# Four mixing and expert layers on one core: a unit of side work over two tiles, and row numbers and sums of the last layer regrouped

## The chip, the cores and the metric

The kernel runs on one core of a Trainium2 chip. The metric is the device time of one execution in microseconds (us). Five engines run side by side, each with its own queue of instructions in program order: TensorE (PE, matmuls; PEld is its weight load), VectorE (DVE), ScalarE (ACT), GpSimd (POOL) and SyncE (SP, here it only issues DMAs). They meet at semaphores. DMAs are issued from the queues of SP, ACT and POOL and are moved by 16 DMA engines.

## The reference

Four layers on x of 4 x 512 tokens with 512 channels. Each layer first mixes along the sequence, then routes tokens to experts, and adds the result to x. The mixing has the same form in each layer, and apart from `sigmoid(r)` it depends on the side input f and on the layer's constants alone, not on x:

```
ek  = exp(min(f, 30));   ekv = ek * f
nf, df = scan forward of (ekv, ek);   nb, db = scan backward        # a = a * decay + ekv_t
euk = exp(min(u + f, 30))
num = nf + nb - ekv + euk * f
den = df + db - ek + euk
out = sigmoid(x) * (num / max(den, 1e-8)) * (0.8 + 0.2 * tf)
```

```
x = x + L0_ffn(mix0(x))    # 16 experts of 512 x 384, 4 of them for each token, and one shared
x = x + L1_ffn(mix1(x))    # 64 experts of 512 x 192, 8 for each token, bfloat16
x = x + L2_ffn(mix2(x))    # a dense layer in emulated float8
x = x + L3_ffn(mix3(x))    # 64 experts of 512 x 192, 8 for each token, at most 64 tokens each
```

## The kernel before

The program is a row of stages with a barrier between any two: unpacking of layer 0's weights, `mix0`, `route0`, `send0`, `tiles0`, `fetch0`, `mix1`, `route1`, `send1`, `tiles1`, `chain`, `tiles3`. `tiles_stage` is the expert layer: tokens lie sorted by expert in HBM (`x_rows`), and a tile is up to 128 rows (64 in `tiles3`) of one expert. For a tile SP loads the expert's weights (`wgu`, `wd`, rings of four) and the rows (`xg`); PE turns the rows (`ps_x`, L1432), multiplies by gate and up weights (`ps_g`, `ps_u`, L1444), turns the middle (`ps_m`, L1453) and multiplies by the down weights (`ps_y`, L1462); ACT copies out of PSUM (`keep_x` L1486, `keep_mid` L1504) and applies the gate (L1498); DVE makes `mid` (L1539) and copies `y` out (L1550, in `tiles3` L1547); POOL sends `y` off. All engines walk the same steps: in step t, PE turns the rows of tile t+1, does gate and up of tile t, turns the middle of t-2 and does down of t-3; DVE does `mid` of t and `y` of t-3; POOL sends `y` of t-3.

**`tiles0`** has 97 tiles. Beside its first 64 tiles the class `Ratios` computes the mixing ratio (num/den times factor) of layers 1 to 3: 16 chunks of columns (c, held in buffer h), three layers each, so 48 units. A unit m is: on DVE a clip (L1720), four scans (L1752, L1753), then max, reciprocal and the final product (L1735, L1737, L1742); on ACT an exponential (L1770 for the unit, L1767 for the next one) and the store of the result; on POOL one product (L1799) and four sums (L1795, `nf+=nb`, `df+=db`, `nf+=euv`, `df+=eu`). `ring_steps` calls it once for each tile: of four tiles (j = 0 to 3) the first three each start a unit, and the last three each finish the unit of the tile before (`vector`: wait for POOL's sums, L1735 to L1742, then the scans of the next unit). The fourth prepares the next chunk (L1713, L1808). The other 33 tiles have no side work.

**`tiles3`** has 64 tiles of 64 rows. Its output rows are added to `out_rows` in HBM by an indirect DMA that accumulates (`add`, L1398). Since two experts may hold the same token, an addition waits until the one before it has landed (`after(pool, summed, 16 * d.n)`). In step t POOL does `facts(t)`, which copies the row numbers and the shares of tile t out of `xg` (L1391, L1392) and itself waits for addition t-4, and then `add(t-3)`. SP loads `xg` of tile t after `facts(t-4)` (L1360), with `wd` (L1371) and `wgu` (L1357) behind it in its queue.

**`chain`** is the float8 layer, token tile by token tile, and it routes for layer 3. At its start SP blanks `x_rows` (L882, 9.4 MB) and 64 spare rows of `out_rows` (L883); POOL waits for both (`filled`) in step 2, ahead of its first scatter (L921). It also writes x as it stands to `out_rows` (L893), to which `tiles3` adds.

**`mix1`** (`apply_stage`) loads 4 MB of ratios in four DMAs (L1822) and multiplies each part on DVE (L1836).

## Time and profile before

| | us |
|---|---|
| median of 3 runs (4017.82 to 4031.26) | 4028.63 |
| the profiled execution, whole | 4027.86 |
| its span, first to last instruction | 4026.1 |
| PE busy | 2099.5 (52%) |
| DVE busy | 2276.1 (57%) |
| POOL busy | 1718.1 (43%) |
| ACT busy | 1065.4 (26%) |
| granted TensorE clock, mean over the span | 0.816 of full |

The stages are strictly one after another, so a busy share of the whole span says little. `tiles0` runs from about 779 to 1835 us, `chain` from 2869 to 3494 us and `tiles3` from 3501 us to the end. Each is read by itself, in windows.

### The profile page before, as it was taken

What the parts mean: (1) busy time and instruction counts of PE and PEld (TensorE: products, weight loads), DVE (VectorE), ACT (ScalarE), POOL (GpSimd) and SP (SyncE); (2) the same over time, 40 slices, a digit from 0 to 9 for tenths busy, and PEclk for the clock granted to TensorE, in tenths of its full rate; (3) what the DMA queues carried; (4) which work ended last, traced back from release to release, by engine and by line L of the source; (5) the groups of instructions that cost most, each with busy time, mean ns of one, the idle gap of its engine ahead of it and who ended that gap; (6) DMA issues with size and microseconds to landing.
All of it is one profiled execution on the core that took longest, in us unless ns stands there. A gap on an engine that the chain in (4) does not pass through costs nothing. (4 is left out here: it accounts for less than half of the span.)

```text
span 4026.1 us, 45043 instructions
## 1 busy us (share of the span) xinstructions
PE 2099.5 (52%) x8359; PEld 1104.5 (27%) x8360; DVE 2276.1 (57%) x3312; ACT 1065.4 (26%) x1937; POOL 1718.1 (43%) x1938
## 2 busy tenths in 40 slices
PE   0000012288788789992321157777344445387776
PEld 0000002144444445551111033333222223232222
DVE  6568873177777774114576467887577777311111
ACT  0010000143433432110101056666344444211110
POOL 0005542544444442005327546665667776322222
PEclk9999995599888989996655589999766666688888
DMA  8786766523232333215743255545642221276654
GB/s 213 172 181 136 152 171 266 195 84 115 91 120 94 120 107 133 70 57 143 252 174 119 84 184 180 166 153 164 164 124 76 69 55 29 62 211 180 183 175 125
DMA packets 229969, 558.46 MB, mean 139 GB/s; under 512 B 75261, under 2 KB 100478, under 8 KB 222596
## 3 DMA queue, kind: packets, MB, share of 16 engines
q1 hardware_dynamic: 144868, 317.70, 25.1%
q0 software_dynamic: 60976, 187.20, 15.9%
q10 hardware_dynamic: 24048, 52.70, 5.5%
q8 instruction: 28, 0.46, 0.0%
q14 instruction: 49, 0.40, 0.0%
HBM read 636.95 MB, written 289.52 MB: 230 GB/s over the span
## 5 line engine op out<-in xcount | busy, mean ns | idle before, releaser
L1444 PE MATMUL tiles_ps_g<-tiles_wgu,tiles_xgT 128*128 (+1 forms) x2056 | 722.3, 494 | 5.0 <-DVE tiles_mid L1539 2.2
L1462 PE MATMUL tiles_ps_y<-tiles_wd,tiles_midT 128*128 (+2 forms) x1222 | 509.7, 534 | 5.5
L1444 PEld LDWEIGHTS tiles_ps_g<-tiles_wgu,tiles_xgT 128*128 128x128 f32 (+2 forms) x2056 | 322.7, 164 | 254.9 <-issue 167.2
L1795 POOL TENSOR_TENSOR all_hT<-all_hT 128x512 f32<-128x512 f32 x192 | 245.6, 1300 | 304.9 <-DVE all_hT L1753 301.1
L1486 ACT ACTIVATE tiles_xgT<-tiles_ps_x 128x512 bf16<-128x512 bf16 (+2 forms) x353 | 196.7, 557 | 555.3 <-PE tiles_ps_x L1432 544.7
L1412 POOL DMA_DIRECT2D l_y_rows<-tiles_y x289 | 168.5, 583 | 366.9 <-DVE tiles_y L1550 347.2
L732 POOL DMA_INDIRECT l_x_rows<-send_rows,send_picked x208 | 212.8, 1023 | 140.5 <-DVE send_picked L700 77.4
L1444 PE MATMUL tiles_ps_u<-tiles_wgu,tiles_xgT 128*128 x776 | 266.4, 486 | 0.0
L1536 DVE RECIPROCAL tiles_den<-tiles_den 128x192 bf16<-128x192 bf16 x192 | 259.8, 1353 | 6.6
L1432 PE MATMUL tiles_ps_x<-all_ident,tiles_xg 128*128 128x128 f32 (+1 forms) x644 | 101.1, 287 | 307.6 <-DMA tiles_xg<-l_x_rows 167.1
L1539 DVE TENSOR_TENSOR tiles_mid<-tiles_sil,tiles_ps_g 64x192 f32<-64x192 f32 x64 | 22.2, 346 | 356.3 <-ACT tiles_sil L1498 341.1
L1462 PEld LDWEIGHTS tiles_ps_y<-tiles_wd,tiles_midT 128*128 128x128 f32 (+2 forms) x1222 | 170.0, 150 | 172.5 <-issue 148.6
L503 PE MATMUL route_ps_lgT<-all_hT,route_gw 128*16 (+3 forms) x64 | 37.1, 734 | 317.7 <-DMA route_gw<-in_l_router 317.7
L1432 PEld LDWEIGHTS tiles_ps_x<-all_ident,tiles_xg 128*128 128x128 f32 (+1 forms) x644 | 75.0, 157 | 419.2 <-issue 418.8
L1381 POOL TENSOR_TENSOR tiles_sil<-tiles_den,tiles_gu 128x192 bf16<-128x192 bf16 x192 | 104.0, 542 | 193.1 <-DVE tiles_den L1536 190.1
L921 POOL DMA_INDIRECT l_x_rows<-chain_rows,chain_picks x128 | 149.1, 1165 | 78.1 <-DVE chain_run L1216 40.3
L1444 PEld LDWEIGHTS tiles_ps_u<-tiles_wgu,tiles_xgT 128*128 128x128 f32 x776 | 149.1, 192 | 105.9 <-issue 5.7
L1737 DVE RECIPROCAL all_hT<-all_hT 128x512 f32<-128x512 f32 x48 | 160.9, 3353 | 7.4 <-DVE all_hT L1735 5.9
L1498 ACT ACTIVATE tiles_sil<-tiles_ps_g 128x384 f32<-128x384 f32 (+1 forms) x161 | 68.3, 424 | 363.4 <-PE tiles_ps_g L1444 202.6
L1432 PE MATMUL tiles_ps_x<-all_ident_bf,tiles_xg 128*128 128x128 bf16 x768 | 76.2, 223 | 161.3 <-DMA tiles_xg<-l_x_rows 95.9
L1391 POOL COPY tiles_ids<-tiles_xg 64x1 int32<-64x1 int32 x64 | 11.3, 177 | 349.1 <-DMA out_rows<-tiles_y,tiles_ids 319.6
L1539 DVE TENSOR_TENSOR tiles_mid<-tiles_sil,tiles_ps_u 128x384 f32<-128x384 f32 x97 | 53.1, 548 | 187.8 <-ACT tiles_sil L1498 187.8
(304 smaller groups left out, 4513.9 us busy)
## 6 DMA issues: line engine op xcount, KB each, us to landing
tiles_wgu<-l_gate_up SPq DMA_DIRECT2D x97, 1536.0 KB
tiles_wd<-l_down SPq DMA_DIRECT2D x97, 768.0 KB
tiles_wgu<-l_gate_up_bf SPq DMA_DIRECT2D x192, 384.0 KB
l_x_rows<-route_zeros SPq DMA_DIRECT2D x24, 2048.0 KB, 29.1
tiles_wgu<-in_l_gate_up SPq DMA_DIRECT2D x64, 768.0 KB
tiles_wd<-l_down_bf SPq DMA_DIRECT2D x192, 192.0 KB
l_gate_up<-unpack_gate_up_out ACTq DMA_DIRECT2D x68, 384.0 KB
tiles_xg<-l_x_rows SPq DMA_DIRECT2D x97, 256.0 KB, 3.1
```

What stands on the lines that cost most here:

```text
L732: pool.indirect_dma_start(x_rows, off, rows[j][:, :], None).then_inc(sent[j], 16)
L921: pool.indirect_dma_start(x_rows, bass.IndirectOffsetOnAxis(ap=picks[i % 3][:, k:k + 1], axis=0), rows[i % 3][:, :], None, bounds_check=r_ ...
L1381: pool.tensor_tensor(sil[t.j][:, :], den[t.j][:, :], gu[t.j][:, 0:inner], ALU.mult).then_inc(gated, 1)
L1412: pool.dma_start(y_rows[bass.ds(d.n * T, T), :], y[d.j][:, :]).then_inc(y_out[d.j], 16)
L1432: last = pe.transpose(ps_x[:, kt, :], xg[t.j][:, kt * P:(kt + 1) * P], ident[0:T, 0:T])
L1444: last = pe.matmul(ps[b][:, 0:hi - lo], xgT[t.j][:, kt, :], home(wgu, at, kt)[:, lo:hi], start=kt == 0, stop=kt == CT - 1)
L1462: last = pe.matmul(ps_y[t.j % 2][:, :], midT[t.j][:, c, :], home(wd, at, c), start=c == 0, stop=c == IC - 1)
L1486: act.activation(xgT[t.j][:, :, :], ps_x[:, :, :], ACT.Copy).then_inc(x_kept, 1)
L1536: dve.reciprocal(den[t.j][:, :], den[t.j][:, :]).then_inc(chain, 1)
L1539: dve.tensor_tensor(mid[t.j][:, :], sil[t.j][:, :], ps_u[b][:, u_at:u_at + inner], ALU.mult).then_inc(mid_done, 1)
L1737: dve.reciprocal(self.df, self.df).then_inc(self.finish, 1)
L1795: add = lambda a, b: pool.tensor_tensor(a, a, b, ALU.add).then_inc(self.sums, 1)
```

## The change

Three things change.

In `tiles0`, a unit takes two tiles: 12 steps for two chunks (`STEPS = 2 * 2 * LATER`), so 96 of the 97 tiles have side work. In the unit's first tile DVE scans (first `ek`, then `ekv`, with a semaphore count after each pair) and POOL sums (first `df`, then `nf`); in its second tile DVE does max, reciprocal and product, and POOL, ACT and DVE prepare the next unit's product, exponential and clip. The max waits for the two `df` sums alone, the product for all five.

In `tiles3`, tiles with even numbers add to `sums[0]` and those with odd numbers to `sums[1]`, each with a semaphore of its own, so that an addition waits for the one two tiles back. `facts` is called for tile t-1 instead of t. A new stage `total` adds the two sums and writes `out_rows`.

In `chain`, x goes to `sums[0]`, and SP has one more blanking DMA of 33 x 64 rows of 2 KB (4.3 MB) to `sums[1]`, for which POOL also waits.

```diff
@@ chain_stage, SP and POOL
-            sp.dma_start(out_rows[TOKENS:, :], blank[:, 0:DIM]).then_inc(filled, 16)
+            sp.dma_start(sums[0][TOKENS:, :], blank[:, 0:DIM]).then_inc(filled, 16)
+            sp.dma_start(sums[1].rearrange("(a p) n -> p a n", p=r_out.tile),
+                         blank[:, 0:DIM].unsqueeze(1).broadcast_to([r_out.tile, TOKENS // r_out.tile + 1, DIM])).then_inc(filled, 16)
...
-                    pool.wait_ge(filled, 32)
+                    pool.wait_ge(filled, 48)
@@ ring_steps
-        for h in range(2):
-            for j in range(RING):
-                body(Tile(2 * turn + h, j), turn, h)
+        for k in range(Ratios.STEPS):
+            body(Tile(Ratios.STEPS // RING * turn + k // RING, k % RING), turn, k)
@@ tiles_stage, POOL
-                after(pool, summed, 16 * d.n)
+                after(pool, summed[d.j % 2], 16 * (2 * d.q + d.j // 2))
                 s.apart(pool, y_kept, d.n + 1)
-                pool.indirect_dma_start(sums, bass.IndirectOffsetOnAxis(ap=ids[d.j][:, :], axis=0), y[d.j][:, :], None,
-                                        compute_op=ALU.add).then_inc(summed, 16)
+                pool.indirect_dma_start(sums[d.j % 2], bass.IndirectOffsetOnAxis(ap=ids[d.j][:, :], axis=0), y[d.j][:, :], None,
+                                        compute_op=ALU.add).then_inc(summed[d.j % 2], 16)
...
-                    if t.exists(n_t):
-                        facts(t)
+                    f = t.back(1)
+                    if f.exists(n_t):
+                        facts(f)
@@ Ratios.vector
+        if second:
+            dve.wait_ge(self.sums, 5 * m + 3)
             dve.tensor_scalar(self.df, self.df, 1e-8, None, ALU.max).then_inc(self.finish, 1)
             self.s.apart(dve, self.finish, 2 * m + 1)
             dve.reciprocal(self.df, self.df).then_inc(self.finish, 1)
...
+            self.s.apart(dve, self.sums, 5 * m + 5)
             dve.wait_ge(self.finish, 2 * m + 2)
+            dve.scalar_tensor_tensor(self.out[l], self.nf, self.factor[:, bass.ds(c, 1)], self.df, ALU.mult, ALU.mult)\
                .then_inc(self.ratio_done, 1)
+            return
...
+        for data, fwd, bwd in ((self.ek[h], self.df, self.db), (self.ekv[h], self.nf, self.nb)):
+            dve.tensor_tensor_scan(fwd, rate.broadcast_to([P, SEQ]), data, 0.0, ALU.mult, ALU.add)
+            dve.tensor_tensor_scan(bwd[:, SEQ - 2::-1], data[:, SEQ - 1:0:-1], rate.broadcast_to([P, SEQ - 1]), 0.0,
+                                   ALU.add, ALU.mult).then_inc(self.scanned, 1)
@@ total_stage, new (SP loads sums[0], ACT loads sums[1], four parts of 1 MB each)
+            for k in range(N):
+                sp.wait_ge(added, k + 1)
+                sp.dma_start(rows(out_rows)[:, k * WIDE:(k + 1) * WIDE], parts[k][0][:, :]).then_inc(stored, 16)
+            sp.wait_ge(stored, 16 * N)
...
+                dve.wait_ge(parts_in[k], 32)
+                dve.tensor_tensor(parts[k][0][:, :], parts[k][0][:, :], parts[k][1][:, :], ALU.add).then_inc(added, 1)
```

The order on DVE in `tiles0`, kernel before, one tile (j = 2) and the start of the next; `all_hT` is the space in which `Ratios` keeps its tensors, the scans are printed as SCALAR_TENSOR_TENSOR with `all_decay`:

```order
L1720 TENSOR_SCALAR all_hT<-all_hT,all_bonus 128x512
L1539 TENSOR_TENSOR tiles0_mid2<-tiles0_sil2,tiles0_ps_u0 128x384
L1550 COPY tiles0_y3<-tiles0_ps_y1 128x512
L1735 TENSOR_SCALAR all_hT<-all_hT 128x512
L1737 RECIPROCAL all_hT<-all_hT 128x512
L1742 SCALAR_TENSOR_TENSOR all_hT<-all_hT,all_factor 128x512
L1752 SCALAR_TENSOR_TENSOR all_hT<-all_decay,all_hT 128x512
L1753 SCALAR_TENSOR_TENSOR all_hT<-all_hT,all_decay 128x511
L1752 SCALAR_TENSOR_TENSOR all_hT<-all_decay,all_hT 128x512
L1753 SCALAR_TENSOR_TENSOR all_hT<-all_hT,all_decay 128x511
L1713 TENSOR_SCALAR all_hT<-all_hT 128x512
L1539 TENSOR_TENSOR tiles0_mid3<-tiles0_sil3,tiles0_ps_u1 128x384
```

The same engine and place in the changed kernel, two tiles, which are one unit:

```order
L1542 TENSOR_TENSOR tiles0_mid2<-tiles0_sil2,tiles0_ps_u0 128x384
L1553 COPY tiles0_y3<-tiles0_ps_y1 128x512
L1800 SCALAR_TENSOR_TENSOR all_hT<-all_decay,all_hT 128x512
L1801 SCALAR_TENSOR_TENSOR all_hT<-all_hT,all_decay 128x511
L1800 SCALAR_TENSOR_TENSOR all_hT<-all_decay,all_hT 128x512
L1801 SCALAR_TENSOR_TENSOR all_hT<-all_hT,all_decay 128x511
L1757 TENSOR_SCALAR all_hT<-all_hT,all_bonus 128x512
L1542 TENSOR_TENSOR tiles0_mid3<-tiles0_sil3,tiles0_ps_u1 128x384
L1553 COPY tiles0_y0<-tiles0_ps_y0 128x512
L1783 TENSOR_SCALAR all_hT<-all_hT 128x512
L1785 RECIPROCAL all_hT<-all_hT 128x512
L1791 SCALAR_TENSOR_TENSOR all_hT<-all_hT,all_factor 128x512
```

Between the last scan and the max (L1735, now L1783) there stood a clip, a `mid` and a `y` of the very next tile; the same three stand there now, but the scans of the next unit no longer follow the product in the same tile.

The order on POOL in `tiles3`, kernel before, three steps after the pipeline has filled:

```order
L1398 DMA out_rows<-tiles3_y0,tiles3_ids0 2112x512
L1391 COPY tiles3_ids0<-tiles3_xg0 64x1
L1392 COPY tiles3_share0<-tiles3_xg0 64x1
L1398 DMA out_rows<-tiles3_y1,tiles3_ids1 2112x512
L1391 COPY tiles3_ids1<-tiles3_xg1 64x1
L1392 COPY tiles3_share1<-tiles3_xg1 64x1
L1398 DMA out_rows<-tiles3_y2,tiles3_ids2 2112x512
```

and in the changed kernel:

```order
L1399 DMA sums0<-tiles3_y0,tiles3_ids0 2112x512
L1392 COPY tiles3_ids3<-tiles3_xg3 64x1
L1393 COPY tiles3_share3<-tiles3_xg3 64x1
L1399 DMA sums1<-tiles3_y1,tiles3_ids1 2112x512
L1392 COPY tiles3_ids0<-tiles3_xg0 64x1
L1393 COPY tiles3_share0<-tiles3_xg0 64x1
L1399 DMA sums0<-tiles3_y2,tiles3_ids2 2112x512
```

The copies of tile 4's row numbers (into `ids0`) stood right behind addition 0, whose numbers they overwrite; now addition 1 stands between the two.

## Rows read from the trace of the kernel before

**Rows 1.** Windows: us, busy us of each engine (instructions), clock, DMA share, GB/s.

```profile
785.00:1535.00 750.00, 606.29 (x1836) 338.17 (x1836) 540.32 (x511) 291.33 (x379) 352.01 (x307) 0.90 0.31 107
1570.00:1800.00 230.00, 230.00 (x786) 131.25 (x785) 33.65 (x54) 39.68 (x81) 14.57 (x27) 1.00 0.26 85
...
3541.00:3561.00 20.00, 20.00 (x70) 7.54 (x68) 4.07 (x8) 3.60 (x12) 5.17 (x9) 1.00 0.91 264
3561.00:3985.00 424.00, 332.32 (x961) 120.55 (x960) 58.47 (x107) 48.73 (x160) 91.51 (x159) 0.86 0.61 182
```

**Rows 2.** Waits, 785 to 1560 us: who waited for whom, us in total, times, longest.

```profile
POOL all_hT L1795 <- DVE all_hT L1753: 301.1, 48, 7.9
...
DVE all_hT L1735 <- POOL all_hT L1795: 188.1, 48, 4.5
...
PE tiles_ps_x L1432 <- ACT tiles_xgT L1486: 140.5, 37, 5.7
```

**Rows 3.** Timeline of DVE in tiles0: start us, us, instruction, [idle before <-releaser].

```profile
1140.75 0.43 DVE L1735 TENSOR_SCALAR all_hT<-all_hT 128x512 f32<-128x512 f32 x1 [3.89 <-POOL all_hT L1795]
1141.33 3.35 DVE L1737 RECIPROCAL all_hT<-all_hT 128x512 f32<-128x512 f32 x1 [0.16 <-DVE all_hT L1735]
1144.81 0.75 DVE L1742 SCALAR_TENSOR_TENSOR all_hT<-all_hT,all_factor 128x512 f32<-128x512 f32 x1
1145.76 1.22 DVE L1752 TENSOR_TENSOR_SCAN all_hT<-all_decay,all_hT 128x512 f32<-128x512 f32 x1 [0.20 <-DVE all_hT L1742]
...
1150.24 0.46 DVE L1720 TENSOR_SCALAR all_hT<-all_hT,all_bonus 128x512 f32<-128x512 f32 x1
1150.62 0.55 DVE L1539 TENSOR_TENSOR tiles_mid<-tiles_sil,tiles_ps_u 128x384 f32<-128x384 f32 x1
1151.08 0.68 DVE L1550 COPY tiles_y<-tiles_ps_y 128x512 f32<-128x512 f32 x1
1155.65 0.43 DVE L1735 TENSOR_SCALAR all_hT<-all_hT 128x512 f32<-128x512 f32 x1 [3.88 <-POOL all_hT L1795]
```

**Rows 4.** Timeline of tiles0, a scan on DVE beside a product on POOL.

```profile
1130.61 2.58 DVE L1753 TENSOR_TENSOR_SCAN all_hT<-all_hT,all_decay 128x511 f32<-128x511 f32 x1
...
1130.82 1.28 POOL L1799 TENSOR_TENSOR all_hT<-all_hT 128x512 f32<-128x512 f32 x1
```

**Rows 5.** Line L1486 in tiles0 (ns min/median/max, first and last start); ACT's timeline.

```profile
L1486 ACT ACTIVATE tiles_xgT<-tiles_ps_x x97: 578/597/598, 786.8 to 1806.4; 128x512 f32<-128x512 f32 x97
...
1704.35 0.60 ACT L1486 ACTIVATE tiles_xgT<-tiles_ps_x 128x512 f32<-128x512 f32 x1 [2.55 <-PE tiles_ps_x L1432]
...
1712.85 0.60 ACT L1486 ACTIVATE tiles_xgT<-tiles_ps_x 128x512 f32<-128x512 f32 x1 [2.55 <-PE tiles_ps_x L1432]
```

**Rows 6.** Line L1486 in tiles3, and PE's timeline there.

```profile
L1486 ACT ACTIVATE tiles_xgT<-tiles_ps_x x64: 384/384/386, 3507.7 to 3984.6; 128x256 f32<-128x256 f32 x64
...
3535.39 0.46 PE L1432 MATMUL tiles_ps_x<-all_ident,tiles_xg 64*128 64x64 f32 x4
...
3540.61 0.46 PE L1432 MATMUL tiles_ps_x<-all_ident,tiles_xg 64*128 64x64 f32 x4
```

**Rows 7.** Waits in tiles3, 3561 to 3985 us.

```profile
POOL tiles_ids L1391 <- DMA out_rows<-tiles_y,tiles_ids: 295.7, 53, 6.6
...
PE tiles_ps_x L1432 <- DMA tiles_xg<-l_x_rows: 91.6, 47, 3.8
```

**Rows 8.** The chain that ended last (start us, us, what), and the last addition.

```profile
3578.17 6.27 DMA out_rows<-tiles_y,tiles_ids
...
4015.98 1.40 POOL L1398 DMA_INDIRECT out_rows<-tiles_y,tiles_ids  x1 [3.08 <-DMA out_rows<-tiles_y,tiles_ids]
```

**Rows 9.** Timeline and window of mix1: four loads of 1 MB.

```profile
1962.84 2.08 SPq L1822 DMA_DIRECT2D mix_ratio<-ratio  x4
...
1967.72 2.29 DVE L1836 TENSOR_TENSOR all_hT<-all_hT,mix_ratio 128x2048 f32<-128x2048 f32 x1 [5.64 <-DMA mix_ratio<-ratio]
...
1966.00:1970.00 4.00, 0.00 (x0) 0.00 (x0) 2.28 (x1) 4.00 (x4) 0.00 (x0) 0.50 1.01 428
```

**Rows 10.** The chain's start: DMA issues (KB each, us to landing), SP and POOL timeline.

```profile
l_x_rows<-chain_blank SPq DMA_DIRECT2D x1, 9376.2 KB, 53.1
...
2881.30 35.00 SPq L883 DMA_DIRECT2D out_rows<-chain_blank  x1
...
2961.26 2.19 POOL L921 DMA_INDIRECT l_x_rows<-chain_rows,chain_picks  x1 [0.31 <-issue]
```

More of the change, by code:

```diff
@@ L1288, in ring_steps @@
             body(Tile(n // RING, n % RING), None, None)
-    rounds = (tiles - 1) // RING
-    with eng.Fori(done, rounds) as q:
-        for j in range(RING):
-            body(Tile(q, j), None, None)
+    if done < rounds:
+        with eng.Fori(done, rounds) as q:
+            for j in range(RING):
+                body(Tile(q, j), None, None)
     for n in range(rounds * RING, tiles + lag):
@@ L1346, in _, with step @@
                 side.begin_sync(sp)
-            def step(t, turn, h):
+            def step(t, turn, k):
                 if t.exists(n_t):
@@ L1413, in step @@
                 if turn is not None:
-                    side.gpsimd(pool, turn, h, t.j)
+                    side.gpsimd(pool, turn, k)
             if side:
@@ L1550, in keep_y, with step @@
                 dve.tensor_copy(y[t.j][:, :], ps_y[t.j % 2][:, :]).then_inc(y_kept, 1)
-            def step(t, turn, h):
+            def step(t, turn, k):
                 if turn is not None:
-                    side.clip(dve, turn, h, t.j)
+                    side.clip(dve, turn, k)
                 if t.exists(n_t):
@@ L1560, in step @@
                 if turn is not None:
-                    side.vector(dve, turn, h, t.j)
+                    side.vector(dve, turn, k)
             if side:
@@ new lines, in exp_chunk, with exp_unit, scalar @@
+    def exp_chunk(self, act, c, h):
+        act.wait_ge(self.clipped, c + 1)
+        act.activation(self.ek[h], self.ek[h], ACT.Exp).then_inc(self.ek_done, 1)
+    def exp_unit(self, act, c, h, l):
+        m = self.LATER * c + l
+        act.wait_ge(self.u_clipped, m + 1)
+        act.activation(self.eu[(h + l) % 2], self.eu[(h + l) % 2], ACT.Exp).then_inc(self.eu_done, 1)
+    def begin_scalar(self, act):
+        self.exp_chunk(act, 0, 0)
+        self.exp_unit(act, 0, 0, 0)
+    def scalar(self, act, turn, k):
+        c, h, l, second = self.place(turn, k)
+        last = l == self.LATER - 1
+        if not second:
+            if last and self.more_chunks(c):
+                self.exp_chunk(act, c + 1, 1 - h)
+            return
+        if not last:
+            self.exp_unit(act, c, h, l + 1)
+        elif self.more_chunks(c):
+            self.exp_unit(act, c + 1, 1 - h, 0)
+        if l > 0:
+            self.store(act, c, l - 1)
+        elif not (isinstance(c, int) and c == 0):
@@ new lines, in product_unit, with gpsimd @@
+    def product_unit(self, pool, c, h, l):
+        m = self.LATER * c + l
+        pool.wait_ge(self.eu_done, m + 1)
+        if not (isinstance(m, int) and m == 0):
+            pool.wait_ge(self.sums, 5 * m)
+        pool.tensor_tensor(self.euv, self.eu[(h + l) % 2], self.f[h], ALU.mult).then_inc(self.sums, 1)
+    def begin_gpsimd(self, pool):
+        self.product_chunk(pool, 0, 0)
+        self.product_unit(pool, 0, 0, 0)
+    def gpsimd(self, pool, turn, k):
+        c, h, l, second = self.place(turn, k)
+        m = self.LATER * c + l
+        last = l == self.LATER - 1
+        if not second:
+            add = lambda a, b: pool.tensor_tensor(a, a, b, ALU.add).then_inc(self.sums, 1)
+            pool.wait_ge(self.scanned, 2 * m + 1)
+            add(self.df, self.db)
+            pool.wait_ge(self.sums, 5 * m + 2)
+            add(self.df, self.eu[(h + l) % 2])
+            pool.wait_ge(self.scanned, 2 * m + 2)
@@ L1915, in _ @@
                 pool.wait_ge(weights_rounded, 2 * 16 * TILES)
-        x_rows = rows_of(3, "x", r3, FP32)
+        x_rows, sums = rows_of(3, "x", r3, FP32), [scratch(f"sums{j}", [TOKENS + r3.tile, DIM]) for j in range(2)]
         with Stage(nc, "float8") as keep:
```

167 lines of the change are left out of this document (82 added, 85 removed).

## The prediction

> **What bounds the kernel now.** I read the windows of each stage first, then the waits inside, then single tiles. The stages do not overlap, so each term is a change of one stage's length.
>
> In `tiles0` the window beside the side work shows PE busy 606 of 750 us with the clock at a mean of 0.90, and the window without it shows PE busy 230 of 230 us at full clock [rows 1]. There a tile takes 8.5 us: 1712.85 - 1704.35 [rows 5], and 27 tiles (x27 on POOL, which then only sends `y`) in 230 us. So 8.5 us is PE's own pace. The whole stage has 97 tiles from 786.8 to 1806.4 us, 1019.6 us for 96 intervals [rows 5]; less 33 at 8.5 (280.5) this leaves 739 us for 63 tiles with side work, 11.7 us each. What makes them slow is a hand-over: POOL waits 301.1 us for DVE's scans, then DVE waits 188.1 us for POOL's sums, 3.9 us in each of 48 units, and PE stands behind both (140.5 us on `keep_x`, which ACT reaches late because its exponential waits for a clip that DVE has queued behind) [rows 2]. One such tile on DVE is 1155.65 - 1140.75 = 14.9 us, of which 3.9 us idle [rows 3].
>
> In `tiles3` PE could go at 5.2 us a tile: it does between tiles 5 and 9, 3540.61 - 3535.39 [rows 6], with PE busy 20 of 20 us at full clock and the DMA engines at 0.91 [rows 1]. From tile 5 (3536 us) to the last (3984.6) 58 tiles take 449 us, 7.7 us each [rows 6]. The wait that ends last is POOL's for the addition before: 295.7 us in 53 waits [rows 7]; one addition takes 6.27 us from issue to landing beside the weight loads [rows 8], and about 1.5 us of POOL's own instructions follow it. PE's 91.6 us of waiting for `xg` [rows 7] is the echo, since SP may load `xg` only after `facts`, which waits for the addition.
>
> **tiles0, part by part.** The work is the same 48 units; it is spread over 96 tiles. Whether a tile then goes at PE's 8.5 us depends on the two-tile sum of every other engine staying under 17.0 us, and on no in-order wait reaching PE.
>
> DVE, first tile: `mid` 0.55, `y` 0.68, four scans. Scans start 1.1 us apart (1145.76 to 1150.24 for four, 4.5 us), so 5.7 us, and 0.4 more for the clip of the next chunk in one unit of three. Second tile: clip 0.46, `mid` 0.55, `y` 0.68, max 0.43, gap 0.16, reciprocal 3.35, product 0.75, 6.4 us [rows 3]. Together 12.1 us of 17.0.
>
> The sums now run beside scans, and that costs: a scan beside a POOL product took 2.58 us in place of 1.2, it ended after the product did [rows 4]. The two `df` sums can meet the two `ekv` scans, and the next unit's product can meet the max or a scan; three collisions at 1.4 us are 4.2 us. 12.1 + 4.2 = 16.3 us, still under 17.0. POOL: five operations at 1.3 us (the product in [rows 4] is 1.28) and two DMA issues of 0.6 are 7.7 us.
>
> The Trainium skill has the rule behind this, in "SBUF — State Buffer", section "Who interferes with whom": a DVE instruction with two SBUF inputs contends with a GpSimd instruction that reads SBUF, and the loser is blocked for the whole instruction. The trace agrees: 2.58 us against 1.2. It speaks against this change, which moves sums beside scans. By the rule alone every one of five POOL operations would block DVE, 12.1 + 5 x 1.3 = 18.6 us for two tiles, or 0.8 us a tile over PE's pace, about +75 us; by the rows the two `nf` sums fall beside reciprocal, `mid` and `y`, and cost nothing.
>
> In-order waits: ACT's exponential of the next unit waits in the second tile for a clip that DVE issues behind the scans of the first tile, which start only when PE has ended the first tile's step (`y` waits for it). It comes at most one step late, and ACT's next `keep_x` is needed by PE a whole step (8.5 us) later. Behind POOL's sums waits only the DMA of `y`, needed four tiles later. DVE's max waits for sums begun a tile earlier. SP's load of f waits for a product that is a few us ahead of it; behind it is a weight load that must wait for PE anyway. None reaches PE.
>
> So 96 intervals at 8.5 us are 816 us, plus 6 us for the slow first tiles: 822 instead of 1019.6, **-197 us**. Bounds: 8.4 us a tile would give -207; DVE at 18.6 us for two tiles (9.3 a tile) -120; at 10.5 us, -5, which I take only as a rival's end.
>
> **tiles3, part by part.** An addition now waits for the one two tiles back, so two are in flight. At 6.3 us to landing plus 1.5 us of POOL, POOL can pass one in (6.3 + 1.5) / 2 = 3.9 us, under PE's 5.2. Next in line are PE (5.2) and the DMA engines: the steady window moves 182 GB/s at a share of 0.61 for a pace of 7.7 to 8 us, the fast one 264 GB/s at 0.91 [rows 1]; at 5.2 us a tile the need is 182 x 7.9 / 5.2 = 276 GB/s, a share near 0.95. This leaves little room, so I take 5.5 us: 58 x (7.74 - 5.5) = **-130 us**. Ends: 5.2 us gives -147, 6.5 us gives -72.
>
> `facts` a tile later moves SP's `xg` load to about 3.5 us into the step of tile t-3, two steps (11 us) before the turn; it lands in 3 to 6 us. `wd` and `wgu` queued behind it on SP have three tiles of lead. I cost this at nothing; the cover is gone if a landing takes over 7 us, and then PE pays the difference each tile.
>
> The Trainium skill, "DMA: Bandwidth & Descriptors", section "Two DMAs through the same engine are not ordered", says that descriptors of one queue start in order but are pipelined. It bears on two additions in one queue; no run here yet has two of them in flight. If they were served strictly one after the other instead, the term above would be near zero, and that is rival C.
>
> The end: now the last four additions are a chain of 4.48 us each (3.08 + 1.40 [rows 8]) when PE is long done; from the last `keep_x` (3984.6) to the last issue (4015.98) are 31.4 us. With two in flight the last issue follows its own `y`, about 17.5 us after the last `keep_x` plus 1.5: **-12 us**.
>
> **The new stage.** Eight loads of 1 MB: first pair in by 4.9 us + 2.5 (in `mix1` the first of 1 MB let DVE start 4.9 us after issue, and the DMA engines then moved 428 GB/s at a share of 1.01 [rows 9]). 12.6 MB in and out at 428 GB/s are 29.4 us, plus 2.5 us of latency ahead, about 2 behind, and 1 for the stage's exit: 35. With a barrier's extra us, **+36 us**. Bounds 30 (stores hidden better) and 48 (280 GB/s in both directions). The DVE sums, 4 x 2.3 us, hide under the loads.
>
> **The chain's blanking.** 4.3 MB more behind 9.4 MB that took 53.1 us beside gathers: 53.1 x 4.3 / 9.6 = 24 us, so it lands near 2957 us. POOL's first scatter goes at 2961.26 [rows 10]. So it is just covered: **+1 us**, between 0 and +20 (SP's issue already blocked 35 us on the second blanking [rows 10], and its next ratio load stands behind the third).
>
> **Sum.** -197 - 130 - 12 + 36 + 1 = -302 us. Against the profiled execution, 4027.86 (span 4026.1 and 1.8 around it), this gives 3726 us; the median, 4028.63, is 0.8 us off, so nothing is to be corrected.
>
> **The rivals.**
> A, as forecast, 62%: 3700 to 3765 us by itself (tiles0 8.4 to 8.9 a tile, tiles3 5.2 to 6.0).
> B, `tiles0` becomes bound by DVE and POOL through the collisions, 12%. For it: [rows 4], and DVE's sum is within 1 us of the limit when all collide. Against: 3.9 us of idle time a unit go, and only three can meet. At 9.3 to 10.0 us a tile it adds 77 to 144 us: 3803 to 3870.
> C, the two additions don't overlap, or the DMA engines bound `tiles3` at 6.5 us and more, 12%. For it: a share of 0.91 at 5.2 us. Against: the same window held that pace for 20 us with additions in it. 3784 at 6.5 us to 3868 with no gain but the stage's cost.
> D, B and C together, 5%: 3860 to 4000.
> E, slower than before, 3%. A sided tile in `tiles0` costs what it costs now, because the lock-out of scans and sums and the hand-over return in each of the two tiles. Then the side work, on 33 more tiles, makes the stage longer: 96 x 11.7 = 1123, +104 us. The point from which the whole is slower is -302 + 96 x (p - 8.5) > 0, p over 11.65 us a tile; at 13 us it is 4158.
> F, better than A (below 3700), 4%. G, the change does not take effect as told (order or waits differ), 2%: about 4060.
>
> **How the numbers follow.** The likeliest is A, 3726 us. The range 3695 to 3850 takes in A, most of B and C and part of F, about 82 in 100. 0.3% (12 us) is about what a measurement can tell here. Faster: A, B, C, D, F, 0.95. Within 0.3%: 0.01. Slower: E, G and what is left, 0.04.
>
> **What would show it.** In the changed profile: PE busy the whole of `tiles0` at full clock and starts of L1486's successor 8.5 us apart; DVE's max waiting for POOL no longer; 820 us from first to last `keep_x`. In `tiles3` 5.2 to 6.0 us a tile, POOL's wait for additions nearly gone, and what idle time is left on PE put down to `xg`. A stage of 35 us at the end. POOL's first scatter in `chain` not waiting for a blanking. The prediction is wrong if `tiles0` holds a pace over 9 us or `tiles3` one over 6.5 us.

## The result, and the profile after

| | before | changed |
|---|---|---|
| median, us | 4023.2 (4 runs, 4017.1 to 4031.3) | 3688.9 (4 runs, 3685.6 to 3693.0) |
| ratio to before | | 0.9168, 95% interval 0.9146 to 0.9191 |
| span of the profiled execution | 4026.1 | 3684.0 |
| granted clock, mean | 0.816 | 0.832 |
| `tiles0`, first to last `keep_x` | 1019.6 | 805.1 |
| `tiles3`, first to last `keep_x` | 476.9 | 325.6 |
| last `keep_x` to the last addition's issue | 31.4 | 17.6 |
| the `total` stage | none | 33.8 |

The kernel is 8.3% faster. The time lies 37 us below the forecast of 3726 and 6 us below the low end of the range. By stage the two spans differ by -342 us: `tiles0` -214.5, `tiles3` with its tail -165, `total` +34, `tiles1` (whose code is the same) +8, `chain` +0.5, all else -4.

The windows of `tiles0`, `tiles3` and `total` in the changed kernel (us, busy us of each engine with instructions, granted clock, DMA share, GB/s):

```profile
900.00:1550.00 650.00, 650.00 (x2217) 370.91 (x2216) 554.24 (x472) 276.53 (x383) 367.37 (x282) 1.00 0.39 131
3330.00:3610.00 280.00, 279.94 (x968) 105.70 (x967) 58.36 (x108) 48.48 (x162) 93.81 (x162) 1.00 0.98 282
3650.00:3684.00 34.00, 0.00 (x0) 0.00 (x0) 9.16 (x4) 0.00 (x0) 0.00 (x0) 0.50 0.91 370
```

PE is busy all of both windows at full clock, where it had 606 of 750 us at 0.90 and 332 of 424 us at 0.86 [rows 1]. In `tiles3` the DMA engines are at 0.98 beside it: two resources are close to full at once.

`keep_x`, now L1489, in `tiles0` and in `tiles3` (ns min/median/max, first and last start), to be read against [rows 5] and [rows 6]:

```profile
L1489 ACT ACTIVATE tiles_xgT<-tiles_ps_x x97: 577/597/597, 783.7 to 1588.8; 128x512 f32<-128x512 f32 x97
...
L1489 ACT ACTIVATE tiles_xgT<-tiles_ps_x x64: 383/383/385, 3297.0 to 3622.6; 128x256 f32<-128x256 f32 x64
```

In `tiles0` the first six intervals take 39.7 us and the 90 behind them 8.50 us each. In `tiles3` the first five take 22.7 us and the 58 behind them 5.22 each, from 5.1 to 5.3 all the way.

Waits in `tiles0` after, 780 to 1625 us, in place of [rows 2]:

```profile
POOL l_y_rows L1414 <- DVE tiles_y L1553: 291.0, 50, 7.2
...
DVE tiles_y L1553 <- PE tiles_ps_y L1465: 104.5, 96, 2.2
...
POOL all_hT L1862 <- DVE all_hT L1801: 69.4, 48, 10.4
```

POOL's sums wait for scans 69.4 us instead of 301.1, DVE's max no longer waits for POOL, and DVE in turn waits for PE. One unit on DVE, two tiles (timeline; in [rows 3] one unit was one tile):

```profile
1112.10 0.69 DVE L1553 COPY tiles_y<-tiles_ps_y 128x512 f32<-128x512 f32 x1 [1.74 <-PE tiles_ps_y L1465]
1112.71 1.21 DVE L1800 TENSOR_TENSOR_SCAN all_hT<-all_decay,all_hT 128x512 f32<-128x512 f32 x1
...
1116.07 2.23 DVE L1801 TENSOR_TENSOR_SCAN all_hT<-all_hT,all_decay 128x511 f32<-128x511 f32 x1
1118.22 1.42 DVE L1757 TENSOR_SCALAR all_hT<-all_hT,all_bonus 128x512 f32<-128x512 f32 x1
1119.56 0.54 DVE L1542 TENSOR_TENSOR tiles_mid<-tiles_sil,tiles_ps_u 128x384 f32<-128x384 f32 x1
1120.70 0.69 DVE L1553 COPY tiles_y<-tiles_ps_y 128x512 f32<-128x512 f32 x1 [0.60 <-PE tiles_ps_y L1465]
1121.31 1.09 DVE L1783 TENSOR_SCALAR all_hT<-all_hT 128x512 f32<-128x512 f32 x1
1122.56 3.35 DVE L1785 RECIPROCAL all_hT<-all_hT 128x512 f32<-128x512 f32 x1 [0.16 <-DVE all_hT L1783]
```

The collisions are there: beside POOL's sums the last scan takes 2.23 us (1.20 alone), the clip 1.42 (0.46 in [rows 3]) and the max 1.09 (0.43). They cost 2.7 us a unit, and they come out of DVE's idle time: PE has none in this window.

Waits in `tiles3` after, 3300 to 3650 us, in place of [rows 7]:

```profile
POOL sums L1399 <- DVE tiles_y L1550: 174.7, 51, 16.8
...
DVE tiles_y L1550 <- PE tiles_ps_y L1465: 94.5, 64, 1.6
```

POOL waits for `y` (174.7 us) and hardly for an addition: L1399 24.8 us in 8 waits, L1392 17.8 in 23, where L1391 had 295.7 in 53 [rows 7]. PE's wait for `xg` is nearly gone: 4.4 us in 2 waits, where it was 91.6 in 47. The stage `total` (timeline: SP's loads, the first and the last sum on DVE):

```profile
3650.18 2.02 SPq L1585 DMA_DIRECT2D total_part<-sums  x4
...
3657.75 2.29 DVE L1603 TENSOR_TENSOR total_part<-total_part 128x2048 f32<-128x2048 f32 x1 [19.01 <-DMA total_part<-sums]
...
3673.21 2.29 DVE L1603 TENSOR_TENSOR total_part<-total_part 128x2048 f32<-128x2048 f32 x1 [3.21 <-DMA total_part<-sums]
```

In `chain` the new blanking took SP 2.5 us to issue, and POOL's first scatter came right behind its gathers, with no wait for it, as in [rows 10]:

```profile
2704.98 2.50 SPq L884 DMA_DIRECT2D sums<-chain_blank  x1
...
2748.78 2.20 POOL L923 DMA_INDIRECT l_x_rows<-chain_rows,chain_picks  x1 [0.30 <-issue]
```

### The profile page after: what moved, and what is told of

The parts are those of the page before. It is cut to its first block and busy times, and to the rows that moved or that the text cites. A ratio compares the mean times of both kernels' runs of the same rounds, so it can differ in the third digit from the quotient of the medians.

```text
span 3684.0 us, 44959 instructions
## 1 busy us (share of the span) xinstructions
PE 1973.7 (54%) x8359; PEld 1057.9 (29%) x8360; DVE 2379.6 (65%) x3316; ACT 1064.4 (29%) x1935; POOL 1795.7 (49%) x1938
## 5 line engine op out<-in xcount | busy, mean ns | idle before, releaser
L1447 PE MATMUL tiles_ps_g<-tiles_wgu,tiles_xgT 128*128 (+1 forms) x2056 | 618.5, 438 | 0.3
L1862 POOL TENSOR_TENSOR all_hT<-all_hT 128x512 f32<-128x512 f32 x192 | 327.8, 1716 | 76.9 <-DVE all_hT L1801 69.4
L1447 PEld LDWEIGHTS tiles_ps_g<-tiles_wgu,tiles_xgT 128*128 128x128 f32 (+2 forms) x2056 | 282.7, 144 | 195.1 <-issue 83.1
L1489 ACT ACTIVATE tiles_xgT<-tiles_ps_x 128x512 bf16<-128x512 bf16 (+2 forms) x353 | 197.0, 558 | 480.0 <-PE tiles_ps_x L1435 479.7
L1414 POOL DMA_DIRECT2D l_y_rows<-tiles_y x289 | 164.3, 568 | 315.1 <-DVE tiles_y L1553 295.7
L1399 POOL DMA_INDIRECT sums<-tiles_y,tiles_ids x64 | 91.2, 1425 | 209.1 <-DVE tiles_y L1550 174.7
L1801 DVE TENSOR_TENSOR_SCAN all_hT<-all_hT,all_decay 128x511 f32<-128x511 f32 x96 | 164.1, 1709 | 0.0
L184 POOL DMA_DIRECT2D l_gate_up_bf<-in_l_gate_up x16 | 9.0, 561 | 288.0 <-PEq L35 288.0
```

Source lines behind the costliest of these rows:

```text
L1399: pool.indirect_dma_start(sums[d.j % 2], bass.IndirectOffsetOnAxis(ap=ids[d.j][:, :], axis=0), y[d.j][:, :], None, compute_op=ALU.add).the ...
L1414: pool.dma_start(y_rows[bass.ds(d.n * T, T), :], y[d.j][:, :]).then_inc(y_out[d.j], 16)
L1447: last = pe.matmul(ps[b][:, 0:hi - lo], xgT[t.j][:, kt, :], home(wgu, at, kt)[:, lo:hi], start=kt == 0, stop=kt == CT - 1)
L1489: act.activation(xgT[t.j][:, :, :], ps_x[:, :, :], ACT.Copy).then_inc(x_kept, 1)
L1801: dve.tensor_tensor_scan(bwd[:, SEQ - 2::-1], data[:, SEQ - 1:0:-1], rate.broadcast_to([P, SEQ - 1]), 0.0, ALU.add, ALU.mult).then_inc(sel ...
L1862: add = lambda a, b: pool.tensor_tensor(a, a, b, ALU.add).then_inc(self.sums, 1)
```

## The experiments

Each kernel was timed beside the kernel before on the same chip (its median there: 4023.6 us for the first four kernels, 4031.6 for the next four, 4024.1 for the last four). The middle four have two runs each, the others four. `keep_x` times are from the profiled execution: first to last in `tiles0` (97 tiles) and in `tiles3` (64 tiles), and the time per tile over the last 58 intervals of `tiles3`. The tail is from the last `keep_x` to the last addition's issue.

| kernel | median, us | ratio, 95% interval | `tiles0` | `tiles3` | per tile | tail |
|---|---|---|---|---|---|---|
| side work over two tiles, alone | 3827.7 | 0.950 (0.948 to 0.953) | 805.9 | 477.9 | 7.81 | 32.7 |
| two sums, numbers later, total, alone | 3898.1 | 0.969 (0.966 to 0.971) | 1014.8 | 332.3 | 5.30 | 17.6 |
| changed, row numbers not delayed | 3841.9 | 0.956 (0.953 to 0.960) | 804.9 | 470.4 | 7.70 | 24.0 |
| changed, one sum, no total | 3692.1 | 0.918 (0.916 to 0.920) | 804.8 | 346.0 | 5.53 | 27.8 |
| side work alone, half of gate/up loaded | 3660.7 | 0.909 (0.902 to 0.915) | 806.0 | 324.6 | 5.22 | 24.5 |
| one sum, half of gate/up loaded | 3665.5 | 0.910 (0.903 to 0.917) | 805.8 | 325.8 | 5.22 | 24.5 |
| changed, half of down's products | 3659.2 | 0.908 (0.902 to 0.915) | 806.1 | 299.6 | 4.77 | 15.8 |
| changed, half of gate/up loaded | 3685.6 | 0.915 (0.909 to 0.921) | 805.0 | 326.3 | 5.22 | 17.6 |
| POOL's sums after all scans | 3690.1 | 0.918 (0.916 to 0.920) | 804.9 | 329.0 | 5.25 | 17.6 |
| one more reciprocal a unit | 3698.2 | 0.919 (0.917 to 0.922) | 805.8 | 336.5 | 5.30 | 17.6 |
| two more reciprocals a unit | 3851.0 | 0.958 (0.956 to 0.961) | 949.2 | 330.0 | 5.25 | 17.5 |
| total in eight parts | 3694.4 | 0.919 (0.916 to 0.921) | 805.4 | 331.2 | 5.25 | 17.7 |

The last four kernels have the `tiles3` of the changed one, which took 325.6 us there; they took 329.0 to 336.5. Differences of some 10 us between two traces of `tiles3` say nothing.

### The two halves of the change, each alone

The first kernel has the new `Ratios` and `ring_steps` with everything else as before; the second is the reverse. Of the first against the changed kernel, in parts:

```diff
@@ tiles_stage, POOL
-                after(pool, summed[d.j % 2], 16 * (2 * d.q + d.j // 2))
+                after(pool, summed, 16 * d.n)
...
-                    f = t.back(1)
-                    if f.exists(n_t):
-                        facts(f)
+                    if t.exists(n_t):
+                        facts(t)
...
-        total_stage(nc, "total", sums, out_rows)
```

> The side work of tiles0 spread over two tiles, alone: one sum, the row numbers of tile t in its own step, no total stage, as in the kernel before. If the stages are independent, this gives only the 214 us that tiles0 lost between the two traces (1019.6 to 805.1 us from first to last keep_x): 4023 - 214 = 3809 us, tiles0 at 8.5 us a tile, tiles3 as before at 7.7 us a tile. Rival, the two halves help each other (other stages moved too, chain and tiles1 among them): the stages between would change with it, and the time would lie more than 12 us from 3809.

> The two sums, the row numbers one tile later and the total stage alone; the side work of tiles0 as in the kernel before. Expected: tiles3 from 525 to 360 us, the total stage +34, the rest unmoved: 4023 - 131 = 3892 us. With the kernel with the side work alone, the gains add up to the whole, 345 us by the traces, 334 by the medians. Rival, an interaction: the gains add up to more or less than that by over 12 us.

Measured: 3827.7 us, a gain of 195.8, and 3898.1 us, a gain of 125.5; together 321 us where the whole gained 334. The second lies 6 us from what was expected, the first 19 us, more than the 12 that were set. The 214 us of `tiles0` are all there (805.9). What is missing in the first lies mostly in stages that no edit touched: `tiles1` took 8.4 us more than before (524.0 in place of 515.6, first to last `keep_x`) and the stages between `tiles0` and `tiles1` 5 more. The expectation had left out the +8 of `tiles1`, though the changed kernel's own trace had shown it; the other 5 are no more than such stages differ by between two profiled runs (526.1 to 532.5 us from the last `keep_x` of `tiles0` to the first of `tiles1` in six kernels). The two gains add up to 13 us less than the whole, one more than the 12 that the rival, an interaction, asked for. It is no interaction that these traces show: the 5 us above, 4 more of the same kind in the second kernel (531.0 in place of 527.4), and its `tiles3` with 332.3 us in place of 325.6, which is within what that stage differs by. `tiles1` is long wherever `tiles0` is the new one, so it belongs to the first half (more on it below).

### Which edit of `tiles3` carries its gain

Two kernels take one of the two edits back: `facts(t)` again in its own step with two sums kept, or one sum and no total stage with `facts` still a tile later (the lines are those of the diff above, one group at a time).

> The changed kernel with the row numbers of tile t taken in its own step again, not a tile later; two sums kept. Theory: two sums give nothing without the delay. POOL waits in the step of tile t for the addition of tile t - 4, which was issued one step earlier; with 6.3 us to landing and 1.5 us of POOL's own instructions the pace is then 7.7 to 7.8 us a tile again, in place of 5.2: 58 x 2.5 = 145 us more, 3689 + 150 = 3840 us. Rival: two sums are enough, since the addition waited for is then already two steps old (the wait counts each sum apart): within 12 us of 3689.

> The changed kernel with one sum in place of two (all additions into out_rows, no total stage), row numbers still a tile later. Theory: each addition waits for the one before, 6.3 us to landing and 1.5 us behind it, so tiles3 goes at 7.7 us a tile: +145 us and a few at its end, less 34 us for the stage that is gone: 3689 + 120 = 3809 us, the same as the side work alone. Rival, the row numbers a tile later carry the gain themselves (the chain of waits ran through the loads of xg): tiles3 stays at 5.2 us and the time falls to 3655 us.

The first came out as the theory had it: 3841.9 us, 7.70 us a tile. With the numbers in their own step, the second sum gives `tiles3` 0.1 us a tile (7.70 against 7.81 with one sum) and a shorter tail. The second did not: 3692.1 us where the theory gave 3809, 5.53 us a tile where it gave 7.7. The rival, 3655 at 5.2 a tile, is nearer, though not met either. A single chain of additions can run at 5.5 us a tile, and the whole pair of second sum and total stage is worth 3 us by the medians, which no measurement here can tell from nothing: by the traces it gains 20 us in `tiles3` and 10 in the tail and pays 34.

POOL's wait for an addition in `tiles3`, in the side work alone, in the changed kernel without the delay, and with one sum (three kernels, waits):

```profile
POOL tiles_ids L1390 <- DMA out_rows<-tiles_y,tiles_ids: 324.3, 60, 6.8
```

```profile
POOL tiles_ids L1392 <- DMA sums<-tiles_y,tiles_ids: 318.0, 60, 6.8
```

```profile
POOL out_rows L1397 <- DMA out_rows<-tiles_y,tiles_ids: 227.5, 61, 6.7
```

The wait falls from 5.4 us to 3.7 us each, though in the last kernel each addition still waits for the one before it. So an addition lands sooner there. From its start to what waits for it are 7.0 us in the mean in the kernel before (its own 1.42 and 295.7 / 53 of waiting [rows 7]), and 5.5 with one sum and the delay, where it is the whole step (5.53). The timelines of POOL and SP say why. Kernel before, one step:

```profile
3745.68 1.42 POOL L1398 DMA_INDIRECT out_rows<-tiles_y,tiles_ids  x1 [0.74 <-issue]
3752.51 0.18 POOL L1391 COPY tiles_ids<-tiles_xg 64x1 int32<-64x1 int32 x1 [5.41 <-DMA out_rows<-tiles_y,tiles_ids]
...
3753.48 1.43 POOL L1398 DMA_INDIRECT out_rows<-tiles_y,tiles_ids  x1 [0.67 <-issue]
...
3745.11 0.48 SPq L1360 DMA_DIRECT2D tiles_xg<-l_x_rows  x1
3745.79 0.44 SPq L1371 DMA_DIRECT2D tiles_wd<-in_l_down  x1
3746.42 0.34 SPq L1357 DMA_DIRECT2D tiles_wgu<-in_l_gate_up  x1
```

One sum with the delay, one step:

```profile
3484.66 1.42 POOL L1397 DMA_INDIRECT out_rows<-tiles_y,tiles_ids  x1 [4.75 <-DMA out_rows<-tiles_y,tiles_ids]
...
3489.47 1.43 POOL L1397 DMA_INDIRECT out_rows<-tiles_y,tiles_ids  x1 [3.06 <-DMA out_rows<-tiles_y,tiles_ids]
...
3486.59 0.50 SPq L1359 DMA_DIRECT2D tiles_xg<-l_x_rows  x1
3487.39 0.34 SPq L1370 DMA_DIRECT2D tiles_wd<-in_l_down  x1
3488.00 0.34 SPq L1356 DMA_DIRECT2D tiles_wgu<-in_l_gate_up  x1
```

Before, the row numbers stood between two additions. When one landed, they were copied, and that released SP's `xg` with `wd` and `wgu` behind it, all 1.3 MB issued within 1.3 us around the next addition, which then took 6.8 us from its start to the next instruction that waited for it. With the numbers a tile later they are copied right behind the addition's issue; the three loads come 1.9 to 3.3 us after it, and it takes 4.8 us in this step, less than the mean of 5.5. Moreover the copies and the gap behind them, 1.0 us (3753.48 - 3752.51), no longer stand between one landing and the next addition. So of the 2.3 us a tile that the delay gives (7.81 to 5.53), about 1.0 is this gap and the rest the faster landing.

The kernel before has the fast landing too, at the start of its `tiles3`, where the DMA engines are at 0.91 [rows 1] (POOL's timeline, and SP's `wd`):

```profile
3543.47 1.44 POOL L1398 DMA_INDIRECT out_rows<-tiles_y,tiles_ids  x1 [0.56 <-issue]
3548.16 0.18 POOL L1391 COPY tiles_ids<-tiles_xg 64x1 int32<-64x1 int32 x1 [3.24 <-DMA out_rows<-tiles_y,tiles_ids]
...
3546.07 0.35 SPq L1371 DMA_DIRECT2D tiles_wd<-in_l_down  x1
```

There `wd` goes 2.6 us after the addition, not beside it, since it still waits for PE, and the addition takes 4.7 us. The next three take 6.0, 5.5 and 7.2 us, with `wd` 2.3, 0.7 and 0.3 us after them. From then on all three loads go with the addition, and it stays between 5.5 and 8.0 us while the engines fall to 0.61.

### Is it the loads that make an addition slow?

Two kernels load only half of an expert's gate and up weights in `tiles3`, from the fifth tile on: the one with the side work alone, and the one with one sum and the numbers a tile later.

```diff
@@ tiles_stage, SP, in both
-                        sp.dma_start(whole(wgu, t.j), gu_dram[bass.ds(t.n, 1), :, :].rearrange("e p n -> (e p) n")).then_inc(gu_in[t.j], 16)
+                        if not isinstance(t.q, int) or t.q > 0:
+                            half = CT * inner
+                            sp.dma_start(whole(wgu, t.j)[:, 0:half], gu_dram[bass.ds(t.n, 1), :, 0:half].rearrange("e p n -> (e p) n"))\
+                              .then_inc(gu_in[t.j], 16)
...
```

> The kernel with the side work alone (tiles3 as before: one sum, row numbers in the tile's own step), but in tiles3 from the fifth tile on only the first half of each expert's gate/up weights is loaded (384 KB in place of 768 KB); the other half of the buffer keeps old weights, so the last rows are another computation. Waits and instructions are the same. Theory: the addition took 6.8 us from its start to the next step's row numbers because the three loads of SP, which the row numbers release, were issued beside it (xg 0.6 us before it, wd and wgu within 0.8 us after), and not by itself: at the end, with no loads, it is 4.5 us. With fewer bytes beside it, it lands sooner and the pace falls from 7.7 to 6.5 to 7.2 us a tile. Rival, 6 us and more is its own latency: the pace stays at 7.7 us within 0.2.

> One sum with the row numbers a tile later, and the same half of the gate/up weights left out in tiles3. There the steps last 4.5 to 6.5 us, 5.36 in the mean, and POOL waits for the addition each time. Theory: these steps are long where the loads delay the addition; with fewer bytes they fall to PE's own 5.1 to 5.2 us and POOL waits for y instead: keep_x of tiles3 from first to last near 322 us in place of 338. Rival, an addition after the other costs more than PE's pace by itself: 338 us stays.

Both run at PE's own 5.22 us a tile. The first went further than the theory's 6.5 to 7.2: with nothing changed but 384 KB less a tile, one sum and row numbers in their own step save the whole 153 us (477.9 to 324.6). Its DMA share and its steps (windows and POOL's timeline):

```profile
3330.00:3610.00 280.00, 280.00 (x966) 105.46 (x964) 58.07 (x107) 48.33 (x161) 92.98 (x161) 1.00 0.77 205
```

```profile
3456.48 1.43 POOL L1403 DMA_INDIRECT out_rows<-tiles_y,tiles_ids  x1 [0.81 <-issue]
3460.44 0.18 POOL L1396 COPY tiles_ids<-tiles_xg 64x1 int32<-64x1 int32 x1 [2.54 <-DMA out_rows<-tiles_y,tiles_ids]
```

4.0 us from the addition's start to the copy that waits for it, in place of 6.8, and about what an addition takes when nothing is loaded (4.5 us between the last ones [rows 8]). So the duration in [rows 8] was no property of the addition: it was set by the loads beside it. Whether by their bytes or by their moment this kernel does not tell, as both changed. Once PE is the bound, `wd` and `wgu` wait for PE again and no longer go with the addition (it starts at 3456.48; SP's timeline):

```profile
3454.12 0.34 SPq L1376 DMA_DIRECT2D tiles_wd<-in_l_down  x1
3454.72 0.34 SPq L1358 DMA_DIRECT2D tiles_wgu<-in_l_gate_up  x1
```

Only `xg` still goes 0.6 us ahead of it. No kernel moved the loads alone, with all bytes and all waits of POOL kept.

The same windows with one sum and all the bytes, and for the side work alone:

```profile
3330.00:3610.00 280.00, 267.39 (x920) 100.51 (x919) 55.55 (x102) 45.93 (x153) 87.36 (x152) 1.00 0.97 264
```

```profile
3330.00:3610.00 280.00, 218.84 (x668) 79.67 (x666) 41.05 (x75) 33.59 (x111) 61.96 (x106) 0.91 0.64 189
```

### What bounds `tiles3` now

```diff
@@ less work for PE
-                for c in range(IC):
-                    last = pe.matmul(ps_y[t.j % 2][:, :], midT[t.j][:, c, :], home(wd, at, c), start=c == 0, stop=c == IC - 1)
+                for c in range(1 if sums is not None else IC):
+                    last = pe.matmul(ps_y[t.j % 2][:, :], midT[t.j][:, c, :], home(wd, at, c), start=c == 0,
+                                     stop=c == (1 if sums is not None else IC) - 1)
```

The other kernel, fewer bytes, has the diff of the section before.

> The changed kernel, but in tiles3 the down product takes only the first of its two chunks of 96 rows, so the last rows are another computation; loads are whole. Theory: PE bounds tiles3 at 5.2 us and the DMA engines, at a share of 0.98, stand right behind it: with about 1 us less of PE work a tile the pace falls by at most 0.2 us, to 5.0 to 5.2, and PE shows idle time after loads. Rival, PE alone bounds it: the pace falls to 4.2 to 4.4 us, 50 to 60 us less in all.

> The changed kernel with half of the gate/up weights left out in tiles3 from the fifth tile on, so the last rows are another computation. Theory: PE bounds the pace, so it stays at 5.2 us while the share of the DMA engines falls from 0.98 to about 0.75. Rival, the DMA engines bound it already: the pace falls below 5.0 us a tile.

With less work on PE 4.77 us a tile, between the theory's floor of 5.0 and the rival's 4.4: neither had it right. With fewer bytes 5.22, as the theory said. The windows of the two (less PE work first):

```profile
3330.00:3580.00 250.00, 235.02 (x851) 90.41 (x850) 57.72 (x106) 47.83 (x159) 91.42 (x157) 0.99 1.04 306
```

```profile
3330.00:3610.00 280.00, 280.00 (x967) 105.53 (x965) 58.10 (x107) 48.25 (x161) 94.19 (x162) 1.00 0.78 205
```

PE is the bound, at 5.22: less work on it shortens the stage, fewer bytes do not. What holds 4.77 has no run of its own. PE's 15.0 us of idle time in the window are waits for `xg` (45 of them); behind these can stand the DMA engines, at a share of 1.04 and 306 GB/s, or POOL's waits for additions, 56.4 us in 49, which hold back the row numbers and with them `xg`. The share of 0.98 in the changed kernel had looked like no room at all; there was at least 0.4 us a tile.

### The room on DVE in `tiles0`

```diff
@@ POOL's sums after all scans
-            pool.wait_ge(self.scanned, 2 * m + 1)
+            pool.wait_ge(self.scanned, 2 * m + 2)
@@ one more reciprocal (two more: range(2)), spare[0] holds ones
+            for j in range(1):
+                dve.reciprocal(self.spare[j + 1][:, :], self.spare[0][:, :])
             dve.reciprocal(self.df, self.df).then_inc(self.finish, 1)
```

> The changed kernel, but POOL starts its two sums of df only after all four scans of the unit, as the sums of nf do anyway. Theory: the sums beside scans are stretched (1.76 us in the median in place of 1.27, scans 1.7 in place of 1.2), but PE bounds tiles0 with DVE some 2 us short of it in two tiles, so nothing hangs on it: 805 us from first to last keep_x, within 12 us of 3689, with scans back at 1.2 us. Rival, the overlap is worth its time: later sums reach the max of the next tile late and PE waits, 48 x 1 to 3 us, 50 to 140 us more.

> The changed kernel with one more reciprocal of DVE in each unit (3.35 us per two tiles, on a spare buffer, read by nobody). Theory: DVE has 2.1 us to spare in two tiles (its waits for PE ahead of y, 0.4 and 1.7 us), so 1.2 us a unit reach PE: tiles0 +58 us, and more if PE's clock falls for the idle time: 3745 to 3790 us. Rival, DVE has more cover (the step order lets y come late): within 12 us of 3689. Rival, DVE bounds tiles0 already: 48 x 3.35 = +161 us.

> Two more reciprocals in each unit, 6.7 us per two tiles. Theory: 4.6 us a unit over PE's 17.0, +221 us, 3910 us, and some more for the clock. The difference to the kernel with one more is then 161 us, all of the added time, since DVE bounds both.

With late sums 3690.1 us, no change, as expected. Its scans L1801 are back at 1.20 us and POOL's sums at 1.33 (groups by line):

```profile
L1801 DVE TENSOR_TENSOR_SCAN all_hT<-all_hT,all_decay 128x511 f32<-128x511 f32 x96 | 114.9, 1196 | 0.0
...
L1862 POOL TENSOR_TENSOR all_hT<-all_hT 128x512 f32<-128x512 f32 x192 | 253.2, 1329 | 183.7 <-DVE all_hT L1801 176.2
```

In the changed kernel they take 1.71 and 1.72 in the mean. There 49 us of scans, 45 of clips and 32 of maxima are lost to collisions, and they cost nothing. Nor does the early start of the `df` sums gain anything: the gain of `tiles0` comes with the unit spread over two tiles.

One more reciprocal was expected to cost 56 to 100 us. It cost 9 us by the medians, but `tiles0` itself did not move (805.8); in the trace the time is in `tiles3` (336.5 us, as above) and ahead of `tiles1`. The rival with more cover had it right. Two more cost 162 us, which is 144 in `tiles0`, where the theory had 221; against the kernel with one more it is 153, where the expectation had 161. The windows of `tiles0` for one and for two more:

```profile
900.00:1550.00 650.00, 650.00 (x2218) 370.85 (x2217) 641.57 (x511) 273.32 (x382) 370.17 (x280) 1.00 0.38 131
```

```profile
900.00:1550.00 650.00, 581.03 (x1879) 322.98 (x1878) 642.69 (x464) 227.32 (x321) 313.88 (x238) 0.97 0.35 120
```

With one more, PE and DVE are both full, 650 and 642 of 650 us. So DVE had about 3.3 us to spare in a unit of 17.0. The waits ahead of `y` in one unit (2.1 us in the expectation) counted too little: DVE's idle time in the whole window is 96 of 650 us, 2.5 us a unit, and when DVE comes later its max no longer falls beside POOL's sums and takes 0.46 us in the mean in place of 1.14. From one to two more `tiles0` grows by 143 us, 3.0 us a unit of the 3.35 that were added; of the 162 us, the 18 that are not in `tiles0`'s 97 `keep_x` lie between the last of them and `tiles1`.

### The total stage

```diff
-    N, WIDE = 4, 4 * DIM
+    N, WIDE = 8, 2 * DIM
```

> The changed kernel with the total stage in eight parts of 512 KB in place of four of 1 MB. Theory: the stage is bound by its 12.6 MB; only the start is shorter, since the first pair lands sooner: the stage 34 to 31 us, 3 us in all, which a measurement can hardly tell. Rival, the stage's length is the chain of load, sum and store of each part: 34 to 26 us or less.

Not even the 3 us: the stage runs from 3658.8 to 3692.7 us, 33.9 in place of 33.8 (the median, 3694.4, is 5 us above the other kernel's and says nothing of this stage). The first sum starts 5.0 us after the loads instead of 7.6, but the last starts after 23.2 instead of 23.0 (timeline of DVE, the first and the last of eight):

```profile
3663.75 1.22 DVE L1603 TENSOR_TENSOR total_part<-total_part 128x1024 f32<-128x1024 f32 x1 [16.43 <-DMA total_part<-sums]
...
3682.01 1.22 DVE L1603 TENSOR_TENSOR total_part<-total_part 128x1024 f32<-128x1024 f32 x1 [1.37 <-DMA total_part<-sums]
```

The sums follow the loads, and loads and early stores share the DMA engines: 12.6 MB at 370 GB/s are 34 us in either cut.

## The prediction, step by step

- **What bounded the kernel**: right for `tiles0`. The hand-over between DVE and POOL was the cause; without it the pace is 8.50 us, PE's own, and the side work alone shows it (805.9 us). For `tiles3` the wait was the right one, its cause was not (below).
- **`tiles0`, -197**: measured -214.5. The pace of 8.5 was met to the hundredth; the term was mis-sized by its "6 us for the slow first tiles". They are fast: their six intervals take 39.7 us, 11 less than six at 8.5; by the order of the steps PE has no middle and no down product in the first of them. That is a wrong sign in a small term, 17 us in all. Without it the forecast would have been 20 us from the result instead of 37.
- **Rule and row in `tiles0`**: the sum by the rule alone, 18.6 us a unit on DVE, did not come: DVE was busy 554 of 650 us, 14.5 in 17.0. The prediction's own 16.3 was too high as well: not three collisions at 1.4 us but one scan (+1.0), the clip (+1.0) and the max (+0.7). By the Trainium skill, "SBUF — State Buffer", section "Who interferes with whom", `tensor_scalar` can take the pair of ports shared with GpSimd too; the clip and the max, with one tensor in SBUF each, agree (1.42 and 1.09 us beside POOL's sums, 0.46 and 0.43 without them).
- **In-order waits reach PE nowhere**: right; PE shows 650.00 busy in 650 us.
- **`tiles3`, -130 by "an addition now waits for the one two tiles back"**: this is the step that failed; that the size came out near (-151) is luck, since the change held the edit that did matter. Two sums without the delay leave 7.70 us a tile; the delay without two sums gives 5.53. The prediction costed the delay "at nothing" and took 6.3 us to landing as fixed; 6.3 was the addition beside three loads that the row numbers had released at that very moment. [rows 8] had both prices in it: 6.27 beside loads, 4.5 between the last additions without any. And [rows 6] had the 5.2 us a tile, for which 5.5 was taken ("This leaves little room"): 16 us of the 21 that this term missed; the other 5 are the first five intervals, 22.7 us in place of 28.2. With the start of `tiles0` that is the miss.
- **xg's load a tile later has cover**: right; PE waits 4.4 us for `xg` in the whole stage.
- **The tail, -12**: -13.8.
- **The new stage, +36**: +33.8.
- **The blanking, +1**: the first scatter did not wait for it, and `chain` changed by 0.5 us.
- **Not in the sum**: `tiles1`, +8.
- **The rivals**: B and E asked for a pace of 9.3 and more in `tiles0`, C for 6.5 and more in `tiles3`; none came near. C's row, a DMA share of 0.91 at 5.2 us a tile, held for the whole stage at 0.98. The argument against C, that the window held 5.2 "with additions in it", was weaker than it looked: it was PE's pace, and the additions of that window started 5.5, 6.8 and 6.3 us apart (3543.47, 3548.99, 3555.77 and 3562.07). The result is F, below 3700, which had 4 in 100: the two terms that were mis-sized, the start of `tiles0` and the pace of `tiles3`, erred on the same side.
- **The range**: its low end, 3695, was A's with 5 us on it. The bounds as the text had them (-207 and -147) made 3699; what fell below it is mostly the start of `tiles0`, for which there was no bound at all.

## What to carry to other kernels

A DMA's time from issue to landing, read beside other transfers, belongs to what was issued with it as much as to itself. Before pricing a chain by it, look at who releases those other transfers: here the waiting instruction itself did, and moving two small copies behind the addition gave what a second accumulator, 4 MB of blanking and a stage of 34 us gave together. When a row shows the bound engine full at some pace and nothing else is shown to bind above it, take that pace, and count the filling of the pipeline from what is not yet running in it.
